# A graph layer on eight cores: landing waits, the issuer of the last store, and where epsilon is added

## The diff under test

The wait for landings goes out of SyncE's stream. The store of the result is issued by ScalarE and not by SyncE. Epsilon is no longer a bias of the root: VectorE writes `sqrt(D * eps)` as a 65th PSUM column beside each of the five result blocks, ScalarE squares and sums 65 columns, the step `ssq / D + eps` on VectorE is gone, and gamma is multiplied once by `sqrt(D)`. The result blocks lie in banks 2, 4, 6, 7, 0 in place of 0, 1, 2, 6, 7.

```diff
--- before.py
+++ after.py
@@ -98,8 +98,6 @@
 EDGE_AT = [(panel, OB) for panel in range(1, len(PANELS))]
 ROWS_AT = {(panel, (2 + j) * OB): (2 * j, 2) for panel in range(1, len(PANELS)) for j in range(PANELS[panel - 1] // P // 2)}
 TOP_AT = (LATE, 5 * OB)
-
-GATHER_AT, NEAR = UNITS.index((len(PANELS) - 2, 6 * OB, OB)), 3
 COPY_ROWS_AT, FOLD_AT = (len(PANELS) - 1, 2 * OB), (len(PANELS) - 1, 4 * OB)
 
 CHUNKS = [(2 * BANK * c, 2 * BANK, 2 * (c % 4)) for c in range(N // (2 * BANK))]
@@ -1606,7 +1604,7 @@
         self.x = m.at("own_x", x_at, [P, NB, D])
         self.h = m.new("own_h", [P, PART, D])
         self.centred = m.new("own_centred", [P, PART, D])
-        self.squares = m.new("own_squares", [P, PART, D])
+        self.squares = m.new("own_squares", [P, PART, D + 1])
         self.h_t = [m.new(f"own_h_t{j}", [D, cols]) for j, cols in enumerate((BANK, (PART - PER) * P))]
         self.h2_t = m.new("own_h2_t", [P, OWN])
 
@@ -1617,7 +1615,6 @@
         self.ident = m.new("own_ident", [P, P])
         self.fold, self.centre = m.new("own_fold", [P, D]), m.new("own_centre", [P, D])
         self.centre2 = m.new("own_centre2", [P, 2, D])
-        self.eps = m.new("own_eps", [P, 1])
 
         self.small = m.new("own_small", [P, SMALL])
         self.w = [self.small[0:D, j * D:(j + 1) * D] for j in range(2)]
@@ -1648,12 +1645,12 @@
     rows_done, greatest_done = k.sem("own_rows_done"), k.sem("own_greatest_done")
     top_ready, top_turned, top_read = k.sem("own_top_ready"), k.sem("own_top_turned"), k.sem("own_top_read")
     h2_out, h2_done, h2_squared, h2_root = k.sem("own_h2_out"), k.sem("own_h2_done"), k.sem("own_h2_squared"), k.sem("own_h2_root")
-    x1_ready = k.sem("own_x1_ready")
+    x1_ready, eps_set = k.sem("own_x1_ready"), k.sem("own_eps_set")
 
     PANEL_BANK = (2, 3, 2, 3, 2, 4, 3)
     HT_BANKS, HW_BANK, EDGE_BANK, TURN_BANKS = (4, 5), 3, 5, (6, 7)
     ROW_BANKS, TOP_BANK = (0, 1), EDGE_BANK
-    H2_BANKS = (0, 1, 2, 6, 7)
+    H2_BANKS = (2, 4, 6, 7, 0)
     ROW_COLS = OWN // len(ROW_BANKS)
     LAST = len(PANELS) - 1
 
@@ -1682,9 +1679,6 @@
         slot, _, nth, used = PLACES[u]
 
         at_least(sp, tile_used, used)
-        if u >= GATHER_AT:
-            near_slot, _, near_nth, _ = PLACES[u - NEAR]
-            sp.wait_ge(loaded[near_nth][near_slot], LOADED_AT[u - NEAR])
         slab, b = first // OB, first % OB
         sp.dma_start(tile(u), o.slab_v[slab][panel][:, b:b + n, :]).then_inc(loaded[nth][slot], 16)
 
@@ -1696,16 +1690,12 @@
                 sp.dma_start(o.small[:], i["small"]).then_inc(weights, 16)
             load_tile(sp, u)
 
-        sp.wait_ge(x1_ready, OB)
-        sp.dma_start(k.out_v, o.rest[:]).then_inc(k.first_stored, 16)
-
     def gpsimd_stream(pool):
         link = Chain(pool, constants)
 
         nc.gpsimd.memset(o.top_one[:], 0.0).then_inc(k.begun, 1)
         link(nc.gpsimd.memset(o.ident[:], 0.0))
         link(nc.gpsimd.memset(o.fold[:], 0.0))
-        link(nc.gpsimd.memset(o.eps[:], LN_EPS))
 
 
         for tensor, base, cols in ((o.ident, 0, P), (o.fold, 0, D), (o.fold, -D, D)):
@@ -1768,13 +1758,17 @@
         root(act, 0)
         root(act, 1)
         scalar_units(act, range(len(UNITS)))
+        act.wait_ge(eps_set, OB)
         for b in range(OB):
 
             act.wait_ge(h2_done, b + 1)
-            nc.scalar.activation(o.squares[:, b, :], k.bank(H2_BANKS[b], D), ACT.Square, accum_out=o.h2_ssq[:, b:b + 1])\
+            nc.scalar.activation(o.squares[:, b, :], k.bank(H2_BANKS[b], D + 1), ACT.Square, accum_out=o.h2_ssq[:, b:b + 1])\
               .then_inc(h2_squared, 1)
         act.wait_ge(h2_squared, OB)
-        nc.scalar.activation(o.h2_sd[:], o.h2_ssq[:], ACT.Sqrt, bias=o.eps[:], scale=1.0 / D).then_inc(h2_root, 1)
+        nc.scalar.activation(o.h2_sd[:], o.h2_ssq[:], ACT.Sqrt).then_inc(h2_root, 1)
+
+        act.wait_ge(x1_ready, OB)
+        act.dma_start(k.out_v, o.rest[:]).then_inc(k.first_stored, 16)
 
     def read_edge(dve, panel):
         halves, m = CHUNKS_OF[panel], CHUNK[panel] // P
@@ -1797,8 +1791,8 @@
             link(nc.vector.reduce_sum(mean, x, AX.X))
             link(nc.vector.tensor_scalar(mean, mean, 1.0 / D, None, ALU.mult))
             link(nc.vector.tensor_tensor(o.centred[:], x, mean.unsqueeze(2).to_broadcast(shape), ALU.subtract))
-            link(nc.vector.tensor_tensor(o.squares[:], o.centred[:], o.centred[:], ALU.mult))
-            link(nc.vector.reduce_sum(var, o.squares[:], AX.X))
+            link(nc.vector.tensor_tensor(o.squares[:, :, 0:D], o.centred[:], o.centred[:], ALU.mult))
+            link(nc.vector.reduce_sum(var, o.squares[:, :, 0:D], AX.X))
             nc.vector.tensor_scalar(var, var, 1.0 / D, LN_EPS, ALU.mult, ALU.add).then_inc(var_ready, 1)
             dve.wait_ge(var_ready, part + 1)
 
@@ -1823,6 +1817,7 @@
             link(nc.vector.tensor_tensor(o.par_product[:, 0:1], o.par[:, 0:1], o.par[:, 1:2], ALU.mult))
             link(nc.vector.tensor_tensor(o.par_product[:, 1:2], o.par[:, 2:3], o.par[:, 3:4], ALU.mult))
             by_slab = o.diag.rearrange("p (s b) -> p s b", b=OB)
+            link(nc.vector.tensor_scalar(o.gamma, o.gamma, math.sqrt(D), None, ALU.mult))
             for cols, product in ((slice(0, OUB), o.par_product[:, 0:1]), (slice(OUB, OB), o.par_product[:, 1:2])):
                 link(nc.vector.tensor_scalar(by_slab[:, :, cols], by_slab[:, :, cols], product, None, ALU.mult))
 
@@ -1848,6 +1843,10 @@
             nc.vector.tensor_reduce(o.top_one[:], k.bank(TOP_BANK, P, rows=slice(0, 1)), AX.X, ALU.max).then_inc(top_read, 1)
             dve.wait_ge(top_read, 1)
             link(nc.vector.tensor_scalar(k.flag[:], o.top_one[:], NO_EDGE_BELOW, None, ALU.is_ge))
+
+        def set_eps(b):
+
+            nc.vector.memset(k.bank(H2_BANKS[b], 1, D), math.sqrt(D * LN_EPS)).then_inc(eps_set, 1)
 
         norm(0)
         scale_diag()
@@ -1864,17 +1863,22 @@
         flag()
         for panel in range(LATE, LAST):
             read_edge(dve, panel)
-        ssq, sd, inv, tmp = o.h2_ssq, o.h2_sd, o.h2_inv, o.tmp[:, 0:OB]
+        dve.wait_ge(own_copied, groups_before(len(PANELS)))
+        for b in range(OB - 1):
+            set_eps(b)
 
         dve.wait_ge(rows_done, LAST)
         nc.vector.tensor_copy(o.h2_t[:, ROW_COLS:OWN], k.bank(ROW_BANKS[1], ROW_COLS)).then_inc(h2_out, 1)
+        dve.wait_ge(h2_out, 2)
+        set_eps(OB - 1)
         read_edge(dve, LAST)
+
+        ssq, sd, inv, tmp = o.h2_ssq, o.h2_sd, o.h2_inv, o.tmp[:, 0:OB]
         for b in range(OB):
 
             dve.wait_ge(h2_squared, b + 1)
             if b == OB - 1:
-                link(nc.vector.tensor_scalar(tmp, ssq[:], 1.0 / D, LN_EPS, ALU.mult, ALU.add))
-                link(nc.vector.reciprocal(inv[:], tmp))
+                link(nc.vector.reciprocal(inv[:], ssq[:]))
             link(nc.vector.tensor_tensor(o.centred[:, b, :], k.bank(H2_BANKS[b], D), o.gamma, ALU.mult))
 
         dve.wait_ge(h2_root, 1)
@@ -1963,6 +1967,7 @@
         pe.wait_ge(h2_out, 2)
         pe.wait_ge(own_copied, groups_before(len(PANELS)))
         for b in range(OB):
+            pe.wait_ge(eps_set, b + 1)
             nc.tensor.matmul(k.bank(H2_BANKS[b], D), o.h2_t[:, b * P:(b + 1) * P], o.fold[:],
                              start=True, stop=True, skip_group_check=True)
 
@@ -1996,7 +2001,7 @@
 
     def tensor_stream(pe):
 
-        pe.wait_ge(constants, 10)
+        pe.wait_ge(constants, 9)
         tensor_units(pe, range(len(UNITS)))
         turn_edge(pe, LAST)
```

## The program it belongs to

```python
h = jnp.maximum(_layernorm(x), 0.0)
# layer 0, users first (2048 rows), then items (3072 rows)
u = par_u[0] * par_u[1] * (diag_u[:, None] * h_u @ W_u) + h_u
i = par_i[0] * par_i[1] * (diag_i[:, None] * h_i @ W_i) + h_i
e = jnp.concatenate([u, i])                     # [5120, 64]
g = adj @ (adj.T @ e)                           # adj is [5120, 5120], f32
x = x + (g - mean(g)) * rsqrt(var(g) + 1e-5) * ln_gamma + ln_beta + h
# layer 1 keeps edges whose softmax score passes a threshold; with none left it adds zero
x = x + relu(msg)
```

## Where the time went without the edit

| | |
|---|---|
| median of 3 runs | 334.86 us (333.83 to 335.65) |
| profiled execution, its own time | 334.24 us |
| its span, first to last instruction, slowest core (core 1) | 332.4 us |
| spans of cores 0 to 7 | 329.9, 332.4, 329.8, 330.3, 328.3, 331.9, 330.0, 329.0 us |
| busy in the span: PE / VectorE / ScalarE | 271.1 / 74.5 / 43.1 us |
| HBM read per core, mean rate over the span | 106.32 MB, 320 GB/s |
| chain that ended last, shares | PE 46%, DMA 45%, VectorE 4%, ScalarE 3% |

### Profiler output for the unedited kernel

How to read it: one execution, slowest core, us unless ns; L and a number is a source line. 1 busy time by engine, 2 the same in 40 slices (tenths; PEclk the granted TensorE clock), 3 DMA queues, 4 the chain that set the end, 5 groups by cost and what they waited for, 6 DMA issues and landing times.

```text
span 332.4 us, 3362 instructions; the slowest of 8 cores (328.3 to 332.4 us)
## 1 busy us (share of the span) xinstructions
PE 271.1 (82%) x1431; PEld 126.1 (38%) x1431; DVE 74.5 (22%) x149; ACT 43.1 (13%) x99; POOL 2.5 (1%) x15
## 2 busy tenths in 40 slices
PE   0579999978999795579979667999695899999982
PEld 0435443533533231153423213433131344548652
DVE  5633767526015000000600000033000003300004
ACT  1214111101500000042000003400000133000002
POOL 3000000000000000000000000000000000000000
PEclk9979999997999799979998998999799799999997
DMA  7999999999999999999999999999999999988950
GB/s 192 330 350 338 328 343 347 335 341 343 345 340 343 337 352 335 343 345 342 335 345 335 352 333 343 349 340 355 342 343 335 343 341 347 331 298 245 296 183 25
DMA packets 9811, 106.74 MB, mean 321 GB/s; under 512 B 1088, under 2 KB 2368, under 8 KB 4544
## 3 DMA queue, kind: packets, MB, share of 16 engines
q1 hardware_dynamic: 9792, 106.49, 94.4%
HBM read 106.32 MB, written 0.16 MB: 320 GB/s over the span
## 4 chain that ended last, share of the span: by engine, by line
PE 46%; DMA 45%; DVE 4%; ACT 3%; issue 1%; SPq 0%; DVEq 0%; ACTq 0%
DMA own_ring<-slab 42%; PE ps L1926 33%; PE ps L1913 5%; PE ps L1903 3%; ACT own_turned L1731 3%; DMA own_x<-x_turned 2%; PE ps L1954 2%; DVE own_emb L1818 1%; DVE own_h L1816 1%; PE ps L1940 1%; PE ps L2006 1%; PE ps L1943 1%; PE ps L1894 0%; ACT own_wide L1739 0%; DVE own_rest L1885 0%
## 5 line engine op out<-in xcount | busy, mean ns | idle before, releaser
L1926 PE MATMUL ps<-own_ring,own_emb 128*64 128x512 f32 (+1 forms) x880 | 196.5, 586 | 32.4 <-DMA own_ring<-slab 26.8
L1926 PEld LDWEIGHTS ps<-own_ring,own_emb 128*64 128x64 f32 x880 | 67.2, 142 | 140.5 <-issue 91.4
L1913 PE MATMUL ps<-own_ident,own_ring 128*128 128x128 f32 x200 | 32.7, 310 | 21.8 <-DMA own_ring<-slab 15.7
L1786 DVE COPY own_edge<-ps 128x512 f32<-128x512 f32 (+2 forms) x7 | 3.8, 539 | 201.5 <-PE ps L1940 175.2
L1913 PEld LDWEIGHTS ps<-own_ident,own_ring 128*128 128x128 f32 x200 | 24.1, 155 | 33.9 <-issue 12.7
L1731 ACT ACTIVATE own_turned<-ps 128x512 f32<-128x512 f32 (+1 forms) x55 | 28.3, 558 | 26.5 <-PE ps L1913 26.4
L1739 ACT ACTIVATE own_wide<-ps 128x512 f32<-128x512 f32 (+1 forms) x7 | 3.8, 538 | 206.1 <-PE ps L1926 206.1
L1838 DVE TENSOR_REDUCE own_greatest<-own_turned 128x1 f32<-128x5120 f32 x5 | 27.4, 5478 | 5.4 <-ACT own_turned L1731 5.4
L1954 PE MATMUL ps<-own_turned,own_edge 128*64 128x320 f32 x152 | 26.5, 434 | 0.0
L1954 PEld LDWEIGHTS ps<-own_turned,own_edge 128*64 128x64 f32 x152 | 12.8, 137 | 12.6 <-issue 8.4
L1903 PEld LDWEIGHTS ps<-own_small,own_h_t 64*128 64x128 f32 x80 | 9.5, 187 | 6.8 <-issue 6.8
(11 more groups left out here) (52 smaller groups left out, 47.4 us busy)
## 6 DMA issues: line engine op xcount, KB each, us to landing
own_ring<-slab SPq DMA_DIRECT2D x31, 2560.0 KB, 31.7
own_ring<-slab SPq DMA_DIRECT2D x8, 1280.0 KB, 30.8
own_ring<-slab SPq DMA_DIRECT2D x15, 640.0 KB, 8.0
own_ring<-slab SPq DMA_DIRECT2D x1, 1536.0 KB, 12.9
own_x<-x_turned SPq DMA_DIRECT2D x8, 160.0 KB, 22.6
own_ring<-slab SPq DMA_DIRECT2D x1, 1024.0 KB, 8.0
own_ring<-slab SPq DMA_DIRECT2D x1, 384.0 KB, 5.4
own_ring<-slab SPq DMA_DIRECT2D x1, 256.0 KB, 3.0
```

Of the source, the lines that this page charges most:

```text
L1913: done = nc.tensor.transpose(k.bank(TURN_BANKS[n % 2], P, m * P), tile(u)[:, at, c:c + P], o.ident[:])
L1926: done = nc.tensor.matmul(k.bank(PANEL_BANK[panel], cols, rows=slice(D * half, D * half + D)), o.emb[:, b, :], tile(u)[:, at, q * cols:(q ...
```

## Timing with the edit

The kernel now needs 0.62% more time.

The changed kernel is slower: the ratio of its time to the time before is 1.0062, 95% interval 1.0049 to 1.0075 (336.14 us, median of 40 runs, against 333.95 us, median of 40). Of 333.95 us the ratio is 2.1 us. The forecast was 333.0 us; it started from 334.86 us, the median of 3 runs, 0.9 us above the median of 40.

What follows compares the result with a forecast made beforehand. PE and the transfers were taken to bound the kernel in turn near the end of the adjacency transfers. Gains of 1.3 to 1.6 plus 0.2 us, some 1.7, gave 334.86 - 1.7 = 333.1, shaded to 333.0 us, between 331.3 and 334.6.

Steps and rivals of the forecast that it cites:

- Without the wait for landings the data are there when PE comes: Near the end of the adjacency transfers: ring transfers start once their slots are consumed, many microseconds earlier, same queue and order.
- That gives back 1.3 to 1.6 us: Core 1, the longest, gets back PE's idle time from 315 us on: 1.3 us, perhaps 1.6 us with small gaps.
- The variance step gives 0.2 us: At the end, the variance step of 0.17 us and its hand-over leave the chain behind the last squares: 0.2 us.
- The memsets and the scaling of gamma cost nearly nothing where it counts: Five tiny memsets before the last products and one scaling of gamma at the start were claimed to cost nearly nothing.
- The store costs the same on either engine: Issuing the result's store takes SyncE 0.35 us; the same was assumed of ScalarE, with no gain counted.
- The span's gain passes to the time: The span's gain of some 1.7 us was taken off the whole time: 334.86 - 1.7 = 333.1 us.
- The strongest way to the other side: Leading cores' transfers take the last core's bandwidth, and the store's first use of ScalarE's queue adds a microsecond: 336.0 us; slower: 0.09.

## Review

### Why the prediction was wrong

The main cause of the slowdown is one that the prediction did not have: the change altered the lengths of SyncE's and VectorE's programs, and with these lengths both go on late behind the last branch. SyncE's next instruction comes 3.6 to 3.9 us behind its branch on the eight cores, in place of 0.5 us, and the stretch from the store to the end grows from 2.60 to 5.89 us. With 11 harmless instructions added, which bring SyncE from 78 back to 89, it was on time and the ratio fell from 1.0062 to 1.0022; with VectorE also at its old 186 instructions (epsilon left as it was) it fell to 0.9968. With the store alone put back on SyncE nothing was mended (1.0087). Five instructions that do nothing, added to VectorE's program in the kernel before, made VectorE late on all cores.

Point by point:

- *Without the wait for landings the data are there when PE comes.* Right. The traffic between 295 and 305 us rose from 229 to 340 GB/s on core 1, its last tile's transfer was issued at 301.0 in place of 319.1 us, and PE was busy for all of 315 to 320 us, where it had been for 3.71 us.
- *That gives back 1.3 to 1.6 us.* The way was right, the size by the measured middle too large. The hold-back alone, taken away with all programs at their old length, gave 0.8 us (ratio 0.9977, interval 0.1 to 1.4 us). The term took PE's idle time as a gain in full. In that run's trace three of the eight cores had their final products at the lower level of TensorE's clock, 2.8 to 3.2 us long in place of 2.4 us; with the store on ScalarE too and the lengths kept it was five, 2.9 to 3.4 us long; in the kernel before none. How much of the missing half microsecond that explains was not separated.
- *The variance step gives 0.2 us.* Right by the traces: from the last product's start to the store 3.12 us before, and 2.91 to 2.92 us after on the five cores whose last product ran at the full clock in both. No run measured it by itself in the time.
- *The memsets and the scaling of gamma cost nearly nothing where it counts.* As work, yes; as five more instructions in VectorE's program, no. Five instructions that wait for nothing, added to the kernel before, cost 0.9 us (ratio 1.0027, interval 0.0 to 1.8 us) and made VectorE late in the last block.
- *The store costs the same on either engine.* Right: issued in 0.38 in place of 0.35 us, landed after 1.8 us on both, and with the programs' lengths kept the end came 2.64 us behind it in place of 2.60 us.
- *The span's gain passes to the time.* This is the step that failed: the sum had no term for the stretch behind the store and so took it as fixed. It grew by 3.3 us. Against it stand the 0.8 us of the waits and the 0.2 us of epsilon: 3.3 - 0.8 - 0.2 = 2.3 us, where 2.1 us were measured. The step also started from 334.86 us, the median of 3 runs; the median of 40 is 333.95 us, and from there the same sum gives some 332.2 us, still further off.
- *The strongest way to the other side* was leading cores that take bandwidth, and a store made slow by ScalarE's queue, with a chance of 0.09 for any slowdown. The store was not slow. The first was not seen as a loss, since without the waits alone the kernel gained 0.8 us; whether it took a part of the expected gain was not measured. That its time, 336.0 us, is near the measured 336.1 us is chance.

What is shown is that program length decides whether the two engines are late, and that the late ones come with an instruction packet moved right behind the branch, while the SyncE that is on time had one earlier: between 314 and 319 us in the kernel before, between 297 and 300 us with its waits satisfied, and between 303 and 309 us with its program padded. From the store on, the queue that fetches these engines' instructions carries four packets where both engines are on time, five where VectorE alone is late, and six where both are, on every core of all seven kernels. That an engine waits for its packet is inferred. The Trainium skill, in "Runtime: NRT & Kernel Launch", section "Instruction fetch mechanics", says that a taken branch whose target isn't in the engine's two-page window forces a fetch of the target page before execution goes on. The extra packet for each late engine agrees with that rule; SyncE went on 3.3 us later for it in the changed kernel. The kernel issues a prefetch hint for this branch at its start, in the late and in the on-time versions alike; the hint did not save the late engines.

Open is where the limits lie and why they work in opposite directions: SyncE was late at 78 and 79 instructions and on time at 89, VectorE on time at 186 and late at 191. The lengths between were not tried. For SyncE the traces narrow it: wherever the early packet came, SyncE had by then started 78 to 83 of the instructions that its trace records, and the late programs reach their branch as the 76th or 77th of these. So it looks as if the short program ends before the point that sets the packet off, but why VectorE goes the other way isn't known. Its branch itself, too, comes 0.3 to 0.4 us behind ScalarE's wherever its program has 191 instructions, in place of 0.03 us.

### What to carry to other kernels

Where a kernel ends with a taken branch, look at the instructions behind it, engine by engine, before and after an edit: here eleven instructions fewer on one engine moved the end of a core by 3.3 us and five more on another by 1.8 us, more than the edit was to bring. When a span grows behind the last store, list the branch and the first instruction of the block it leads to, and look for an instruction packet between them. To measure an edit by itself, keep each program's length with waits that are long satisfied.

### What the runs showed of the hardware

- From its branch to the first instruction behind it an engine took 0.6 us on VectorE and 0.5 us on SyncE where it was on time, and 1.9 to 3.9 us and 3.3 to 3.9 us where it was late.
- Long satisfied waits cost SyncE little time, but they count as instructions: 22 of them folded into 11, which took 1.1 us in all, 0.1 us each, ahead of a barrier in which SyncE then stood for 25 us.
- The granted clock fell to 0.50, TensorE's level of 1.2 GHz, in the last products on two of eight cores of the changed kernel (0 and 1) at a cost of 0.6 and 0.8 us; on core 3 it fell just before their end, at 0.06 us. Before the change it fell on all cores only after the products, during PE's idle end. On cores 0 and 1 PE was busy for all 15 us from 305 to 320 us, but that the lack of gaps is the cause isn't shown: in the kernel with its waits satisfied core 3 had 13.40 of these 15 us and its clock fell inside the products, while core 1 had 14.73 us and kept the full clock; and on the other chip the products of one core of the kernel that still waits for landings took 2.94 us. Core 1 of the kernel after, by stage (busy time of PE, its weight loads, VectorE, ScalarE and GpSimd; then clock, DMA share, GB/s):

```profile
323.80:325.20 1.40, 1.35 (x12) 1.35 (x13) 0.22 (x1) 0.53 (x4) 0.00 (x0) 1.00 0.00 0
325.40:327.10 1.70, 1.70 (x9) 1.53 (x8) 0.67 (x3) 0.63 (x4) 0.00 (x0) 0.50 0.00 0
```
